# Mean over positions and low-rank rows by matmuls of 32 columns in four strips of the array

**Trace summary.** One profiled execution on the slowest core, in us unless ns is written; L12 is line 12 of the kernel. 1 busy time (PEld: TensorE's weight loads), 2 busy tenths in 40 slices (PEclk: granted clock), 3 DMA queues, 4 the chain that ended last, 5 costly groups with the idle time before them and its releaser, 6 DMA issues.

```text
span 2026.0 us, 25138 instructions; the slowest of 8 cores (2009.3 to 2026.0 us)
## 1 busy us (share of the span) xinstructions
PE 1890.2 (93%) x8748; PEld 864.6 (43%) x8748; DVE 1266.6 (63%) x1430; ACT 391.5 (19%) x536; POOL 169.2 (8%) x324
## 2 busy tenths in 40 slices
PE   3899999999999999999999899999998999999973
PEld 3433344444444444444443344444443444444442
DVE  5137966544467666666627966544468878888763
ACT  3133322111111111111132332111111111111113
POOL 3000000000001111111010001000000000000000
PEclk8799999999999999999999999999999999999987
DMA  9233355554465766666484344555556777787669
GB/s 175 35 74 136 57 92 90 89 89 84 84 115 97 142 137 137 138 139 138 92 140 156 53 84 84 86 88 89 89 112 147 182 179 181 186 186 157 158 207 307
DMA packets 92080, 253.71 MB, mean 125 GB/s; under 512 B 10771, under 2 KB 11285, under 8 KB 91825
## 3 DMA queue, kind: packets, MB, share of 16 engines
q0 software_dynamic: 46080, 151.02, 44.6%
q1 hardware_dynamic: 45718, 100.05, 14.3%
q10 hardware_dynamic: 160, 1.05, 0.2%
HBM read 337.83 MB, written 65.24 MB: 199 GB/s over the span
## 4 chain that ended last, share of the span: by engine, by line
PE 68%; DVE 13%; DMA 9%; issue 6%; ACT 1%; SPq 1%; DVEq 0%; POOL 0%; ACTq 0%; POOLq 0%
PE ps L674 58%; DMA W<-U 7%; DVE W L1059 2%; DVE Cr L1055 1%; DVE A L1048 1%; DVE B L1048 1%; PE ps L632 1%; DMA OUT<-B 1%; DVE B L1055 1%; PE ps L642 1%; DVE A L1218 1%; PE ps L666 1%; DVE A L1249 1%; PE ps L634 1%; PE ps L637 1%
## 5 line engine op out<-in xcount | busy, mean ns | idle before, releaser
L674 PE MATMUL ps<-Cr,W 128*128 128x512 bf16 x3072 | 696.6, 380 | 2.3 <-DVE Cr L1055 1.7
L674 PE MATMUL ps<-B,W 128*128 128x512 bf16 x2048 | 464.0, 382 | 27.5 <-DVE cc L1267 12.3
L674 PE MATMUL ps<-A,W 128*128 128x512 bf16 x2048 | 459.3, 379 | 9.4 <-DVE A L1055 3.7
L1059 DVE TENSOR_TENSOR W<-W 128x2048 bf16<-128x2048 bf16 x320 | 390.8, 1221 | 120.0 <-DMA W<-U 93.3
L674 PEld LDWEIGHTS ps<-Cr,W 128*128 128x128 bf16 x3072 | 300.6, 98 | 367.9 <-issue 8.4
L674 PEld LDWEIGHTS ps<-B,W 128*128 128x128 bf16 x2048 | 199.4, 98 | 280.0 <-issue 49.9
L674 PEld LDWEIGHTS ps<-A,W 128*128 128x128 bf16 x2048 | 199.6, 98 | 254.3 <-issue 16.2
L363 POOL DMA_DIRECT2D W<-V x128 | 67.7, 531 | 941.2 <-PE ps L674 673.5
L363 POOL DMA_DIRECT2D W<-U x128 | 67.5, 529 | 761.1 <-PE ps L674 471.3
L1104 DVE TENSOR_TENSOR cc<-cc,ps 128x512 f32<-128x512 f32 x32 | 22.0, 687 | 131.7 <-PE ps L674 131.7
L1486 ACT ACTIVATE A<-A 128x1024 f32<-128x1024 bf16 x32 | 33.8, 1057 | 277.8 <-DVE A L1296 218.5
(11 more groups left out here) (345 smaller groups left out, 1609.0 us busy)
## 6 DMA issues: line engine op xcount, KB each, us to landing
W<-V POOLq DMA_DIRECT2D x128, 512.0 KB, 7.2
W<-U POOLq DMA_DIRECT2D x128, 512.0 KB, 8.0
OUT<-A SPq DMA_DIRECT2D x32, 512.0 KB, 5.2
OUT<-B SPq DMA_DIRECT2D x32, 512.0 KB, 16.2
A<-u POOLq DMA_DIRECT2D x32, 256.0 KB, 27.4
XD<-A SPq DMA_DIRECT2D x32, 256.0 KB, 2.0
B<-XD SPq DMA_DIRECT2D x32, 256.0 KB, 3.9
B<-u POOLq DMA_DIRECT2D x32, 256.0 KB, 10.2
```

The costliest lines, as they stand in the source:

```text
L674: m = t.matmul(b, W[:, slot * 2048 + i * 128:slot * 2048 + i * 128 + 128], mov(i), start=(first and i == 0), stop=(last and low is None an ...
L1059: v.tensor_tensor(wsl(out), wsl(a), wsl(b), op).then_inc(dW, 1)
```

**Old kernel.**

| what | value |
|---|---|
| time, median of 3 | 2028.96 us (2023.82 to 2181.12) |
| the profiled execution, its own time | 2027.59 us |
| span of the profiled execution, slowest core | 2026.0 us (cores 2009.3 to 2026.0) |
| TensorE matmul busy | 1890.2 us, 93% |
| VectorE busy | 1266.6 us, 63% |
| ScalarE busy | 391.5 us, 19% |
| the two layers' products (L674) | 696.6 + 464.0 + 459.3 us |
| chain that ended last | PE 68%, DVE 13%, DMA 9%, issue 6% |

**Task.**

```python
K = _s4_kernel(Lambda, p, q, B, Ct, step, L)            # 4096 taps
y = irfft(rfft(u, n=2*L) * rfft(K, n=2*L), n=2*L)[..., :L] + D[0] * u
x = _layernorm(u + y, axis=-1)
W_head = U_top * relu(S_top * alpha + beta)[None, :] @ Vh_top      # rank 64
W_tail = U_tail * S_tail[None, :] @ Vh_tail                        # rank 4032
delta = (U_tail_r * S_tail_r) * relu(D)[None, :] @ R @ Vh_tail_r   # rank 4
ffn = einsum('bsi,oi->bso', x, W_head + W_tail + delta) + bias
out = _layernorm(x + ffn, axis=-1)
```

**Modification.** The mean's matmuls leave the sweep and come behind it in one series. Each has 32 instead of 128 columns of weights, and four of them, of four successive chunks or states, write four strips of 32 partitions of the same bank. The matrix of the subtraction and the constants take the sum over the four strips. The rank-4 rows are gathered in the same way, 32 weight columns for each chunk (4 that count, with those of other chunks behind them), and the matrix that spreads them takes the first four rows of each strip. The low-rank part waits for four chunks at a time. The wait for the last state stands ahead of the series' state part.

```diff
@@ -173,8 +173,8 @@
     Cr = sb("Cr", 128, 24 * TOK, BF16)
     cc = sb("cc", 128, 2816, BF16)
     onesd = sb("onesd", 128, 128, F32)
-    Vrb = sb("Vrb", 128, 128, BF16)
-    repb = sb("repb", 4, 128, BF16)
+    Vrb = sb("Vrb", 128, 160, BF16)
+    repb = sb("repb", 128, 128, BF16)
     Scol = sb("Scol", 128, 32, F32)
     D1 = sb("D1", 128, 1, F32)
     mu = sb("mu", 128, 6, F32)
...
@@ -581,7 +581,7 @@
                 if c == 0 and p:
                     t.wait_ge(dE2, e2(0, 15, Y_12))
                 for tb in range(2):
-                    zb, m_b = bank((c % 2) * 2 + tb), bank(6 + tb)
+                    zb = bank((c % 2) * 2 + tb)
                     u0, u1 = cht(u, 2 * c, tb), cht(u, 2 * c + 1, tb)
                     if c < 15:
                         t.matmul(zb, HRb[:, 0:128], u0, start=True, stop=False, skip_group_check=True)
@@ -589,19 +589,11 @@
                                      skip_group_check=True)
                         if c == 0:
                             m.then_inc(pZ, 1)
-                    t.matmul(m_b, gw[:, 0:128], u0, start=(c == 0), stop=False, skip_group_check=True)
-                    t.matmul(m_b, gw[:, 128:256], u1, start=False, stop=False, skip_group_check=True)
-                if c:
+                if 0 < c < 15:
                     for tb in range(2):
-                        zb, m_b = bank((c % 2) * 2 + tb), bank(6 + tb)
                         t.wait_ge(aZ, 30 * p + 2 * (c - 1) + tb + 1)
-                        if c < 15:
-                            t.matmul(zb, MTb, zst(c, tb), start=False, stop=True,
-                                     skip_group_check=True).then_inc(pZ, 1)
-                        m = t.matmul(m_b, gw[:, 256:384], zst(c, tb), start=False, stop=(c == 15),
-                                     skip_group_check=True)
-                        if c == 15:
-                            m.then_inc(pM, 1)
+                        t.matmul(bank((c % 2) * 2 + tb), MTb, zst(c, tb), start=False, stop=True,
+                                 skip_group_check=True).then_inc(pZ, 1)
                 if p == 0 and c in (1, 3, 5, 7):
                     g = c // 2
                     if g == 0:
@@ -623,6 +615,20 @@
                     for tb in range(2):
                         t.matmul(bank(4 + tb), onesd[:, :], acc[:, tb * 512:tb * 512 + 512],
                                  start=True, stop=True).then_inc(pSt, 1)
+
+            for k in range(0, NCH, 4):
+                for tb in range(2):
+                    for s in range(4):
+                        w = gw[:, 128 * (s % 2):128 * (s % 2) + 32]
+                        t.matmul(bank(6 + tb)[32 * s:32 * s + 32, :], w, cht(u, k + s, tb), start=(k == 0),
+                                 stop=False, skip_group_check=True)
+            t.wait_ge(aZ, 30 * (p + 1))
+            for c in range(1, 16, 4):
+                for tb in range(2):
+                    for s in range(4 if c < 13 else 3):
+                        m = t.matmul(bank(6 + tb)[32 * s:32 * s + 32, :], gw[:, 256:288], zst(c + s, tb),
+                                     start=False, stop=(c + s >= 12), skip_group_check=True)
+            m.then_inc(pM, 2)
 
             def conv_out(k):
                 c, b = divmod(k, 2)
@@ -642,7 +648,6 @@
                     m = t.matmul(bank(2 * (k % 3) + tb), NMb, MR[:, tb * 512:tb * 512 + 512],
                                  start=False, stop=True, skip_group_check=True)
                 m.then_inc(pX, 1)
-            t.wait_ge(aZ, 30 * (p + 1))
             if p:
                 t.wait_ge(sCl, 16)
             conv_out(0)
@@ -660,11 +665,13 @@
                 conv_out(k)
                 less_mean(k)
 
-            for k in range(NCH):
-                t.wait_ge(dT, 32 * p + k + 1)
+            for k in range(0, NCH, 4):
+                t.wait_ge(dT, 32 * p + k + 4)
                 for tb in range(2):
-                    m = t.matmul(bank(6 + tb)[0:4, :], Vrb[:, 4 * k:4 * k + 4], cht(u, k, tb),
-                                 start=(k == 0), stop=(k == NCH - 1), skip_group_check=True)
+                    for s in range(4):
+                        o = 4 * (k + s)
+                        m = t.matmul(bank(6 + tb)[32 * s:32 * s + 32, :], Vrb[:, o:o + 32], cht(u, k + s, tb),
+                                     start=(k == 0), stop=(k == NCH - 4), skip_group_check=True)
             m.then_inc(pTd, 1)
 
             def product(slot, b, mov, first, last, ready=None, low=None):
@@ -703,7 +710,7 @@
                 if j in (10, 11):
                     t.wait_ge(dE, de(p, j - 2, E_22))
                     tb = j - 10
-                    t.matmul(bD, repb[:, :], ch(u, 13)[0:4, tb * 512:tb * 512 + 512],
+                    t.matmul(bD, repb[:, :], ch(u, 13)[:, tb * 512:tb * 512 + 512],
                              start=True, stop=True).then_inc(pRep, 1)
                 t.wait_ge(sW[sl["a11"]], LOAD[J, "a11"])
                 if j >= 2:
...
@@ -1592,14 +1600,15 @@
     put("Str", np.concatenate([f32("L0_ffn_S_tail_r").reshape(-1), one]), slice(0, 5))
     put("fD", np.concatenate([f32("L0_ffn_D").reshape(-1), one]), slice(0, 5))
     QL = np.zeros((5, 128), np.float32)
-    Rep = np.zeros((4, 128), np.float32)
+    Rep = np.zeros((128, 128), np.float32)
     Rm = f32("L0_ffn_R")
     for g in range(4):
         QL[0:4, 32 * g:32 * g + 4] = Rm
         QL[4, 32 * g + 4:32 * g + 6] = 1.0
-        Rep[0:4, 32 * g:32 * g + 4] = np.eye(4)
+        for i in range(4):
+            Rep[32 * i:32 * i + 4, 32 * g:32 * g + 4] = np.eye(4)
     put("QL", QL, slice(0, 5))
-    put("Rep", Rep, slice(0, 4))
+    put("Rep", Rep)
     Vr = f32("L0_ffn_Vh_tail_r")
     put("Vr", Vr.reshape(4, NCH, 128).transpose(2, 1, 0).reshape(128, 128))
     tl = np.tan(np.pi * np.arange(L, dtype=np.float64) / L)
...
```

More of the change, by code:

```diff
@@ L49 @@
     "kvs", "qz", "br", "ww1", "ww2", "ws", "wsi", "a1", "a2", "x", "b1", "b2", "y", "ty", "X", "tx", "Y",
-    "wt2", "wt3", "vrb", "repb", "sk", "ql", "nmb", "idb", "onb", "mub",
+    "wt2", "wt3", "vrb", "vrb2", "repb", "sk", "ql", "nmb", "idb", "onb", "mub",
     "sl0", "sl1", "sl2", "sl3", "Fr", "Fi", "pA", "pB", "pC", "pD", "sAB", "sCD", "s1", "s2", "er",
@@ L959, in vector_kernel_gen @@
         v.scalar_tensor_tensor(wt4[:, :, 3], ww(14), -1.0, ww(4), OP.mult, OP.mult).then_inc(kDV, 1)
-        v.tensor_copy(Vrb[:, :], C("Vr")).then_inc(kDV, 1)
-        v.tensor_copy(repb[:, :], C("Rep")[0:4, :]).then_inc(kDV, 1)
+        v.tensor_copy(Vrb[:, 0:128], C("Vr")).then_inc(kDV, 1)
+        v.tensor_copy(Vrb[:, 128:160], C("Vr")[:, 0:32]).then_inc(kDV, 1)
+        v.tensor_copy(repb[:, :], C("Rep")).then_inc(kDV, 1)
         v.scalar_tensor_tensor(col[0:5, 94:95], C("fD")[0:5, :], 0.0, C("Str")[0:5, :],
@@ L1460, in scalar_program @@
             s.wait_ge(pTd, p + 1)
-            s.copy(ch(u, 13)[0:4, :], ps[3][0:4, :]).then_inc(aTd, 1)
+            s.copy(ch(u, 13), ps[3][:, :]).then_inc(aTd, 1)
             results(0)
@@ L1580, in shared_maps @@
     put("mu45", np.where((r == 4) | (r == 5), 1.0, 0.0))
-    put("mu1", np.where(np.arange(128) == 1, -1.0, 0.0))
+    put("mu1", np.where(r == 1, -1.0, 0.0))
     put("mg", np.stack([np.where((np.arange(128) // 32 == g) & (r < 6), 1.0, 0.0) for g in range(4)],
@@ L1584, in shared_maps @@
     NM = np.zeros((128, 128), np.float32)
-    NM[0:2, :] = -1.0
+    NM[r < 2, :] = -1.0
     put("NM", NM)
```

**Forecast.** The prediction took the kernel to be bound by TensorE in the sweep. From 2029 us it took off 10 for the first sweep and 8 for the second, giving 2011 us, 0.9% faster, range 1999 to 2031.

**Effect.** Run time went down by 0.57%.

The kernel takes 2017.12 us (median of 5), before it 2027.58 us (median of 5, two of them taken since the table above); the ratio is 0.9943, 95% interval 0.9923 to 0.9962. In each kernel's five one execution is far longer (2181.12 and 2279.15 us; in the second, four cores have a granted clock of 0.83 instead of 0.96), and the ratio is over the other four.

What follows compares the result with a forecast made beforehand.

Steps and rivals of the forecast that it cites:

- 10 us from the first sweep: First sweep: 15 shorter steps give back about 18 us, the series behind them takes 7; gain about 10 us.
- 8 from the second: Second sweep: it wants its last input tiles sooner, but transfers are already full (168 GB/s), so 8 us allowed.
- bound by TensorE: Sweep step: twelve matmuls take 2.59 us; without the mean's six, a step takes about 1.4 us.
- The series was put at 7 us: Behind the sweep: 94 matmuls with 32 columns, 20.3 us singly, 5.2 us with four strips at once; 7 taken.
- The low-rank rows were to bring nothing: First layer's start: 64 matmuls shrink from 13.97 to about 4 us, no gain; TensorE only waits longer, perhaps at lower clock.

**Why the time fell by 0.6% and not by 0.9%.**

The forecast was 2011 us, 10 us from the first sweep and 8 from the second; the kernel takes 2017.12 us, inside the range of 1999 to 2031. The main cause of the gain is that the mean's matmuls leave the loop of the sweep at little cost, since four matmuls with 32 columns, each on its own strip of the array, run at once. The mean's 94 matmuls take 5.29 us in each pass instead of 20.29 us for the same series with 128 columns. With the series in the same place but with 128 columns the kernel took 1.0124 times the time of before, with strips 0.9943 times. The largest part of what is missing, 4.3 us, is in the first sweep, where shorter steps uncovered waits for VectorE and TensorE's clock fell.

Point by point:

- The sweep was said to be bound by TensorE, and a step to fall from 2.59 to about 1.4 us once the mean's six matmuls are gone. It fell to 1.38. This step held.
- The series was put at 7 us, between 5.2 us for four strips at once (24 rounds of at most four at 0.216 us; the 94/4 that was written gives 5.1) and 20.3 us for one at a time. It takes 5.29 us, close to the lower bound. The Trainium skill (TensorE: Matmul & The Clock Gate, the part on packing small matmuls) has 2.38 times for three column strips; here four strips give 20.29/5.29 = 3.8 times over a series of 94, so the trace agrees that strips overlap, and shows that this series comes near the full factor of four.
- The second sweep was to gain 8 us, less than its steps would give, since its last input tiles arrive no sooner. It gained 7.6 (43.2 to 35.6 us, mean of eight cores). On seven of the eight cores the last wait ahead of the series is for a load (0.38 to 2.07 us) that was not waited for before, at a DMA share of 1.08, so the reason held. That the number is so close is in part luck: the series was 1.7 us cheaper than the 7 put down, and two waits for ScalarE on every core (2.00 and 1.34 us, before one of 0.28) were not foreseen. What these cost beside the loads no run shows.
- The low-rank rows were to bring nothing, because VectorE's sums set the start of the layer's products. The matmuls shrank from 13.97 to 3.64 us, and the fifth product still began 29.97 us behind their start, before 29.96; in between TensorE waits longer, and one product runs partly at the lower clock (6.06 us instead of 3.62), as the forecast allowed. With the low-rank rows gathered as before, and only the mean by strips, the kernel took 0.9929 times the time of before, with both 0.9943, with intervals that overlap. This held.
- The first sweep was to gain about 10 us and gained 5.7 (52.0 to 46.3). This is the term that was mis-sized. The estimate shortened the steps and left out the four groups of query rows, small fp32 matmuls that share a pair of banks. Each group needs ScalarE's copy (1.00 us) and VectorE's operation (1.27 us) of the group before. Two steps of 2.59 us hid that up to waits of 0.33, 0.48 and 0.48 us; two steps of 1.4 us don't. TensorE waits 1.88, 1.53 and 0.81 us on one core, and behind the waits the granted clock, which was 1.00, 1.00 and 0.83 in three stretches of 10 us before, is 0.72, 0.67 and 0.75, with matmuls 0.43 us apart instead of 0.216. With seven matmuls of no use ahead of each wait the clock of that core stayed at 1.00 and the sweep took 42.6 us (mean of the cores): 3.7 us are the clock's. With the groups four steps apart instead of two the waits went as well, the sweep took 37.0 us and the kernel 0.9887 times the time of before: the missing 4.3 us, and 5 more.
- Between the second convolution and the end 4.2 us of the gain are lost again: the second pass's products take 837.4 instead of 834.8 us, and what follows 76.7 instead of 75.1. The experiments also have 837 to 839 us for the products, whether or not the low-rank rows are in strips. What causes it stays open, and it may be scatter: the products' stage lies between 826.5 and 841.5 us on the eight cores before, and between 832.9 and 842.0 after. Only one profile of the kernel before was taken, and no run was aimed at it.

**What to carry to other kernels.**

Take matmuls with few useful columns out of a loop only if they can run side by side in strips behind it; moved alone, they cost what they cost before (here the kernel became 1.2% slower). Before a loop is made faster, look for every chain over other engines that its old length hid, here banks that VectorE frees two steps later: it comes up as a wait, and TensorE's clock can fall behind the wait too. Work that ends before another engine's chain does is not worth shortening.

**What was not expected of the hardware.**

Behind waits of 1.88, 1.53 and 0.81 us, some 9 us apart, the granted clock was 0.72 and 0.67 over 20 us on one core; 21 matmuls of no use in these waits held it at 1.00 and shortened the stretch from 46.3 to 42.6 us (mean of the cores). The waits alone don't decide it. On two of the eight cores the same program kept more of the clock (0.83 and 0.80 in the same windows), and their convolutions began at 125.0 and 125.1 us, the others' between 128.9 and 131.1 us. In the run with only the mean by strips, whose first sweep is the same, one core had waits of 1.88, 2.03 and 2.04 us and kept a clock of 1.00 over the same 20 us. What makes the difference between cores stays open.
